# State-space scan kernel: which vector-engine operations stand behind the odd scans, and a later turn of the second half of u

## The chip, the cores and the metric

One NeuronCore of a Trainium2 chip runs the whole program. The metric is the time of one execution on the device in microseconds (us); lower is better. The engines are named as in the profile: PE (matrix), DVE (vector), ACT (scalar), POOL (GpSimd), SP (issues the transfers).

## The reference

The input is 8 rows of 1024 tokens by 128 features. Each row goes through a forward and a backward Mamba block (256 inner channels, 16 states each), a gated mix of both directions, and after that a mixture of 8 experts with top-2 routing. The part that the change touches is the Mamba block:

```python
xz = layer_norm(x) @ W_in + b_in;  xp, z = split(xz)
xp = silu(causal_dw_conv(xp)); dt, Bm, Cm = split(xp @ W_xproj)
delta = softplus(dt @ W_dt + b_dt)
u  = delta * xp                                  # "the input" of the scan
h[t] = exp(delta*A)[t] * h[t-1] + u[t] * Bm[t]   # for 256 channels x 16 states
y  = sum_n h * Cm + xp * D;  y = y * silu(z);  out = x + y @ W_out + b_out
```

## The kernel before

**Units and groups.** A row is cut into four units: forward on tokens 0 to 511 (unit 0) and 512 to 1023 (unit 1), backward on 512 to 1023 (unit 2) and 0 to 511 (unit 3). A unit has 256 x 16 = 4096 recurrences of 512 steps, which are 32 groups of 128 partitions. One group is one slot: one scan instruction of DVE (`scan`, L887) over 128x512. A row has 128 slots, the kernel 8 rows and so 1024 scans. In units 0 and 2 POOL saves each group's last value (`carry`, L467), and the scans start from zero; in units 1 and 3 the scans start from these values and POOL saves nothing. This text calls units 0 and 2 the saving units and units 1 and 3 the reading units.

**One order for all engines.** Every engine runs the same loop over slots s, and in each slot it issues what its own `step` lists. `unit(rel)` is true for the unit whose slot 0 lies at s - rel: `unit(-16)` is work for a unit done 16 slots before that unit's first scan, in slot 16 of the unit before. In DVE's step the scan comes first and the other operations of that slot directly behind it. Semaphores keep the engines in order, and ACT and PE may run one to two slots ahead of DVE.

**What a slot takes.** ACT computes the decay `da` (L668, four buffers). The factor u * Bm is made in `uB`, a 128x8x128 tile per 128 tokens and state: a round of 8 slots (`ROUNDS` = 4 rounds in a unit) needs 16 of them, of which ACT makes 12 (`times_b`, L655) and DVE 4 (`times_b`, L871, one per call). PE turns them into PSUM (`bb`, L1082), and DVE scans `da` against `bb` into `hs`, a ring of eight. POOL multiplies two groups at once by C (`two_groups`, L471, 128x1024), after the odd slot's scan. PE reduces four groups over the states (`reduce`, L1099), and the scan that reuses the ring's place waits for that (`reduced`).

**What prepares the next unit.** On its way come: `silu_x` (DVE L843), `product_dbl` (PE L1045), softplus on ACT, `softplus_residue` (POOL L444, two halves), `softplus_sum` (DVE L855), `make_delta` (DVE L860, two halves), `silu_z` (DVE L849), `make_u` (POOL L453, two halves), `turn_u` (PE L1070, two halves, the first behind `silu_z`), and `take_u` (ACT L645, two halves). Once a row PE's `turn_x2` waits for the last `take_u`. Which operands lie where matters below: `times_b`, `make_delta`, `softplus_sum` and `make_x3` (L936) read and write SBUF alone; the scan, `silu_x`, `silu_z` and `gate_y` (L896) read one operand from PSUM; POOL works in SBUF alone.

The second stage (the experts, from 2171 us on) is untouched.

Of the kernel before, what the change touches and what calls it, by code (L numbers as in the profile page):

```python
# [98 lines left out]
RSLOTS = GROUPS // ROUNDS  # L99
FIRST, LAST = -72, 124  # L100
TD = 1
# [6 lines left out]
def mamba(nc, ctx, ident, cols, mhalf, x, ln_w, ln_b, W_in, b_in, conv_w, conv_b, W_xproj, W_dt,  # L108
# [297 lines left out]
    def _(pool):  # L406
# [33 lines left out]
        def softplus_residue(b, u, half):  # L440

            pool.wait_ge(exp_ready.sem, exp_ready.at(b, u + 1))
            pool.wait_ge(back_ready.sem, back_ready.at(b, u + 1))
            nc.gpsimd.tensor_tensor(w1p[:, half, :], ex[:, half, :], w1p[:, half, :], ALU.subtract) \  # L444
                .then_inc(resid_ready.sem, 1)
# [46 lines left out]
        def step(b, s, before, after):  # L492
            unit, whole, slot = clock(b, s, before, after)
            for half in range(NH):
                if at := unit(-21 + half):
                    softplus_residue(*at, half)
                if at := unit(-18 + 2 * half):
                    make_u(*at, half)
            for c in range(NCH):
                if (row := whole(147 + GROUPS * c)) is not None:  # L500
                    sum_directions(row, c)
            if (row := whole(-71)) is not None:
                rstds_in(row)
            if (row := whole(223)) is not None:
                rstds_gated(row)
            if 0 <= s < SLOTS and s % 2 == 1:
                two_groups(b, s - 1)

        for s in range(FIRST, SLOTS):
            step(0, s, False, True)  # L510
# [8 lines left out]
    def _(act):  # L519
# [175 lines left out]
        def step(b, s, before, after):  # L695
            unit, whole, slot = clock(b, s, before, after)
            if at := slot(-2):
                decay(*at)
            for r in range(ROUNDS):
                for i in range(6):  # L700
                    if at := unit(RSLOTS * r - 9 + i):
                        per = 4 * (4 - TD)
                        for k in range(per * i // 6, per * (i + 1) // 6):
                            times_b(*at, r, k)
            if at := unit(-37):
                conv(*at, 0)
            if at := unit(-35):
                tanh_x(*at, 0)
            if at := unit(-34):
                conv(*at, 1)  # L710
            if at := unit(-32):
                tanh_x(*at, 1)
            if at := unit(-29):
                take_dbl(*at)
            if at := unit(-27):
                take_bt(*at)
                absolute(*at, 0)
            if at := unit(-26):
                rectified(*at, 0)
            if at := unit(-25):  # L720
                absolute(*at, 1)
                rectified(*at, 1)
            if at := unit(-24):
                nc.scalar.preload_act_table_set("natural_log_exp_and_others")
                softplus_exp(*at)
            if at := unit(-23):
                softplus_one(*at)
                softplus_ln(*at)
            if at := unit(-22):
                softplus_back(*at)  # L730
                gate_z(*at, 0)
            if at := unit(43):
                take_out(*at)
            if at := unit(-21):
                nc.scalar.preload_act_table_set("exp_and_others")
            if at := unit(-19):
                gate_z(*at, 1)
            if at := unit(-18):
                tanh_z(*at)
            if at := unit(-15):  # L740
                take_u(*at, 0)
            if at := unit(-13):
                take_u(*at, 1)
            for k in range(TILES // 2):
                if (row := whole(22 + 2 * k)) is not None:
                    make_x1(row, range(2 * k, 2 * k + 2))
                if (row := whole(-60 + 2 * k)) is not None:
                    make_x2(row, range(2 * k, 2 * k + 2))
            for c in range(NCH):
                if (row := whole(150 + GROUPS * c)) is not None:  # L750
                    gate(row, c)
            if (row := whole(-43)) is not None:
                evacuate_x2(row)
            if (row := whole(215)) is not None:
                take_sum(row, after)
# [15 lines left out]
    def _(dve):  # L771
# [35 lines left out]
        for d in range(2):  # L807
            for h in range(NH):
                at = 2 * d + h
# [128 lines left out]
        def step(b, s, before, after):  # L938
            unit, whole, slot = clock(b, s, before, after)
            if 0 <= s < SLOTS:  # L940
                scan(b, s)
            for r in range(ROUNDS):
                for i in range(4):
                    if at := unit(RSLOTS * r - 8 + i):
                        for k in range(TD * i, TD * (i + 1)):
                            times_b(*at, r, k)
            for half in range(NH):
                if at := unit(-36 + 3 * half):
                    if at[1] % 2 == 0:
                        fix_edge(*at, half)  # L950
                if at := unit(-34 + 3 * half):
                    silu_x(*at, half)
                if at := unit(33 + 4 * half):
                    gate_y(*at, half)
                if at := unit(-19 + half):
                    make_delta(*at, half)
            if at := unit(-21):
                softplus_sum(*at)
            if at := unit(-17):
                silu_z(*at)  # L960
            for c in range(NCH):
                if (row := whole(151 + GROUPS * c)) is not None:
                    gated_sum(row, c)
            for k in range(TILES // 2):
                if (row := whole(-76 + k)) is not None:
                    stats_in(row, range(2 * k, 2 * k + 2))
                if (row := whole(218 + k)) is not None:
                    stats_gated(row, range(2 * k, 2 * k + 2))
                if (row := whole(228 + 2 * k)) is not None:
                    normalise_sum(row, range(2 * k, 2 * k + 2))  # L970
            if s > FIRST and (row := whole(-72)) is not None:
                aggregate_in(row)
            if (row := whole(222)) is not None:
                aggregate_gated(row)
            if (row := whole(240)) is not None:
                make_x3(row)
# [11 lines left out]
    def _(pe):  # L988
# [159 lines left out]
        def step(b, s, before, after):  # L1148
            unit, whole, slot = clock(b, s, before, after)
            inside = s < SLOTS  # L1150
            if at := slot(-2):
                turn_back(*at)
            for half in range(NH):
                if at := unit(3 + 4 * half):
                    skip(*at, half)
            for m in range(RSLOTS):
                if at := unit(LAG + 3 + 4 * m):
                    reduce(at[0], RSLOTS * at[1] + m)
            for half in range(NH):
                for i, ks in enumerate(((0,), (1, 2), (3,))):  # L1160
                    if at := unit(-40 + 4 * half + i):
                        for k in ks:
                            product_x(*at, half, k)
            for half in range(NH):
                if at := unit(-32 + 2 * half):
                    product_dbl(*at, half)
            if at := unit(-28):
                turn_b(*at)
                product_delta(*at, 0)
            if at := unit(-26):  # L1170
                product_delta(*at, 1)
            for part in range(NH + 1):
                if at := unit(40 + part):
                    product_out(*at, part, inside, after)
            if at := unit(-23):
                product_z(*at, 0)
            if at := unit(-20):
                product_z(*at, 1)
            for half in range(NH):
                if at := unit(-16 + 2 * half):  # L1180
                    turn_u(*at, half)
            for c in range(NCH):
                for k in range(2):
                    if (row := whole(148 + GROUPS * c + k)) is not None:
                        products_gated(row, c, k, inside)
            if (row := whole(-44)) is not None:
                turn_x2(row)
            if (row := whole(214)) is not None:
                turn_sum(row, inside, after)
# [761 lines left out]
```

## Time and profile before

| | before |
|---|---|
| median of 3 runs | 2789.18 us (2783.96 to 2791.08) |
| the profiled execution | 2794.86 us, its span 2793.1 us |
| busy: PE, DVE, ACT, POOL | 2040.5, 2213.1, 2071.8, 1876.1 us |
| scans (first to last) | 73.5 to 2170.9 us |

Busy time is counted from an instruction's start to its end in the record, so time in which an instruction is held after its start counts as busy. "Idle" is what lies between instructions. A slot of a DVE instruction in the record begins some 0.08 us before the end of the one ahead of it, since the engine overlaps them.

### The profile page before, as it was taken

Reading aid. Unit: us, or ns where it says so; the run is one execution under the profiler, and the core shown is the slowest. Engines: PE = TensorE matmul, PEld = TensorE weight load, DVE = VectorE, ACT = ScalarE, POOL = GpSimd, SP = SyncE. Lnnn points to the kernel's source line nnn. Section 1 sums busy time; section 2 is a strip of 40 time slices with the busy share of each in tenths; the row PEclk is TensorE's granted clock in tenths of the full one; section 3 lists DMA queues with packets and bytes.
Section 4 is the critical chain, followed back from the end, with each engine's and each line's share of the span. In section 5 each row is a group of like instructions: output and inputs, shape, how many; then the busy total and the mean of one; then the engine's idle time right before and its main releaser. Section 6 shows DMA issues by size and latency. Waiting matters only on the chain. (4 is left out here: it accounts for less than half of the span.)

```text
span 2793.1 us, 41175 instructions
## 1 busy us (share of the span) xinstructions
PE 2040.5 (73%) x10777; PEld 1215.8 (44%) x10777; DVE 2213.1 (79%) x3360; ACT 2071.8 (74%) x4136; POOL 1876.1 (67%) x1436
## 2 busy tenths in 40 slices
PE   4777787778777877887787778777877524999930
PEld 2433443344344433443344444343444323999920
DVE  3888898989898989898988898888899554555753
ACT  4988898889888988888798889888987111566621
POOL 1677677767776776777677767766777355654776
PEclk8888999888998998899889989988897655999965
DMA  7322222222222222232222222222222335777832
GB/s 247 79 59 54 54 65 62 54 62 69 62 57 63 62 61 65 64 75 66 65 65 62 54 62 62 64 54 61 58 66 56 94 119 187 245 250 238 272 97 64
DMA packets 157573, 256.74 MB, mean 92 GB/s; under 512 B 24348, under 2 KB 66520, under 8 KB 157016
## 3 DMA queue, kind: packets, MB, share of 16 engines
q1 hardware_dynamic: 148888, 225.11, 29.1%
q0 software_dynamic: 8192, 16.79, 2.1%
q10 hardware_dynamic: 256, 12.06, 1.3%
q8 instruction: 101, 1.65, 0.3%
q14 instruction: 136, 1.11, 0.1%
HBM read 199.33 MB, written 66.60 MB: 95 GB/s over the span
## 5 line engine op out<-in xcount | busy, mean ns | idle before, releaser
L471 POOL TENSOR_TENSOR hs<-hs,Crep 128x1024 f32<-128x1024 f32 x512 | 1216.3, 2379 | 240.4 <-DVE hs L887 214.6
L1082 PEld LDWEIGHTS bb<-ident,uB 128*128 128x128 f32 x4096 | 521.5, 154 | 675.1 <-issue 379.6
L668 ACT ACTIVATE da<-Drep,negA 128x512 f32<-128x512 f32 x1024 | 731.4, 714 | 108.2 <-DVE hs L887 101.6
L1082 PE MATMUL bb<-ident,uB 128*128 128x128 f32 x4096 | 694.7, 303 | 109.5 <-DVE hs L887 97.2
L887 DVE TENSOR_TENSOR_SCAN hs<-da,bb 128x512 f32<-128x512 f32 x512 | 610.0, 1207 | 134.2 <-PE Y L1099 90.9
L887 DVE TENSOR_TENSOR_SCAN hs<-da,carry,bb 128x512 f32<-128x512 f32 x512 | 641.2, 1267 | 83.4 <-PE Y L1099 65.7
L655 ACT ACTIVATE uB<-uT,BT 128x256 f32<-128x256 f32 x1536 | 688.1, 497 | 0.0
L871 DVE TENSOR_SCALAR uB<-uT,BT 128x256 f32<-128x256 f32 x512 | 356.5, 697 | 3.1 <-ACT uT L645 3.1
L1099 PE MATMUL Y<-hs,red 128*32 128x512 f32 x2048 | 309.3, 660 | 12.2 <-POOL hs L471 11.8
L1027 PE MATMUL W<-x2T,Wk 128*128 128x512 f32 x512 | 259.2, 612 | 5.7 <-DVE Wk L828 5.0
L1039 PE MATMUL W<-x2T,Wz 128*128 128x512 f32 x128 | 98.2, 861 | 173.9 <-ACT fbT L676 173.9
L444 POOL TENSOR_TENSOR w1p<-ex,w1p 128x512 f32<-128x512 f32 x64 | 95.8, 1497 | 183.5 <-ACT w1p L633 183.5
L1898 PEld LDWEIGHTS Ob<-wbuf,hT 128*128 128x128 f32 x1472 | 192.0, 191 | 16.1 <-ACT hT L1576 0.2
L1898 PE MATMUL Ob<-wbuf,hT 128*128 128x128 f32 x1472 | 193.4, 274 | 0.0
L467 POOL COPY carry<-hs 128x2 f32<-128x2 f32 x256 | 47.6, 186 | 208.2 <-DVE hs L887 208.1
L1888 PE MATMUL Hb<-xhi,w1s 128*128 128x512 f32 x368 | 160.8, 438 | 0.0
L1478 POOL DMA_INDIRECT xg_scratch<-xln,slot x128 | 128.5, 1004 | 43.4 <-issue 36.0
L1045 PE MATMUL W<-xp,Wdbc 128*96 128x512 f32 x128 | 90.7, 799 | 90.5 <-DVE xp L843 90.5
L1504 POOL DMA_INDIRECT ya<-yg_scratch,slot x128 | 128.9, 1007 | 36.9 <-issue 36.9
L1570 ACT ACTIVATE xhi<-Tx 128x512 fp32r<-128x512 f32 x46 | 27.5, 599 | 125.6 <-PE Tx L1874 122.8
L1757 DVE TENSOR_TENSOR Ob<-Ob,wbuf 128x512 f32<-128x512 f32 x46 | 32.1, 698 | 108.8 <-PE Ob L1898 108.8
L1576 ACT ACTIVATE hT<-Hb,wbuf 128x512 f32<-128x512 f32 x184 | 116.3, 683 | 0.0
(192 smaller groups left out, 2876.1 us busy)
## 6 DMA issues: line engine op xcount, KB each, us to landing
Drep<-delta_scratch SPq DMA_DIRECT2D x256, 256.0 KB, 4.6
Crep<-c_scratch SPq DMA_DIRECT2D x512, 64.0 KB, 2.1
w1s<-w1tab_scratch SPq DMA_DIRECT2D x46, 512.0 KB, 4.0
wbuf<-wtab_scratch SPq DMA_DIRECT2D x46, 450.0 KB, 4.7
delta_scratch<-lg SPq DMA_DIRECT2D x64, 256.0 KB, 2.0
xtile<-xg_scratch SPq DMA_DIRECT2D x46, 256.0 KB, 3.0
yg_scratch<-ytile SPq DMA_DIRECT2D x46, 256.0 KB, 2.3
xn<-in_L_attn_x SPq DMA_DIRECT2D x8, 512.0 KB, 6.9
```

What stands on the lines that cost most here:

```text
L471: nc.gpsimd.tensor_tensor(h, h, Crep[:, r:r + 1, :].to_broadcast([P, 2, CH]), ALU.mult) \
L655: nc.scalar.activation(uB[:, r % 2, t, :, 32 * n:32 * n + 32], uT[:, u % 2, t, :].rearrange("p (g c) -> p g c", c=32), ACT.Copy, scale=BT[ ...
L668: nc.scalar.activation(da[:, s % DEEP, :], Drep[:, k, :], ACT.Exp, scale=negA[:, at:at + 1]) \
L871: nc.vector.tensor_scalar(uB[:, r % 2, t, :, 32 * n:32 * n + 32], uT[:, u % 2, t, :].rearrange("p (g c) -> p g c", c=32), BT[:, u % 2, t, ...
L887: nc.vector.tensor_tensor_scan(directed(hs[:, s % HRING, :], d), directed(da[:, s % DEEP, :], d), directed(bb[:, s % DEEP, :], d), initial ...
L1027: product = nc.tensor.matmul(W[:, half, :], Wk[:, d, k, P * half:P * half + P], x2T[:, at:at + CH], start=(k == 0), stop=(k == TAPS - 1))
L1082: last = nc.tensor.transpose(bb[:, s % DEEP, P * t:P * t + P], uB[:, r % 2, t, k, :], ident[:, :])
L1099: last = nc.tensor.matmul(Y[32 * q:32 * q + 32, half, :], red[:, :], hs[:, s % HRING, :], start=False, stop=(r == ROUNDS - 1), skip_group_ ...
L1478: nc.gpsimd.indirect_dma_start(out=xg[b], out_offset=bass.IndirectOffsetOnAxis(slot[:, b, k, t:t + 1], 0), in_=xln[:, b, t, :], in_offset= ...
L1504: nc.gpsimd.indirect_dma_start(out=ya[:, c % NF, k, j, :], out_offset=None, in_=yg[b], in_offset=bass.IndirectOffsetOnAxis(slot[:, b, k, t ...
L1888: last = nc.tensor.matmul(Hb[:, n % HB, :], w, xx[:, g % 2, :], start=(m == 0), stop=(m == 2))
L1898: last = nc.tensor.matmul(Ob[:, q, j, :], hT[:, n % HB, P * j:P * j + P], wbuf[:, k, E_W2 + DM * f:E_W2 + DM * f + DM], start=(f == 0 and ...
```

## The change

It moves instructions in the slots and adds or removes none.

- DVE's four `times_b` of a round stood one each behind scans 8r-8, 8r-7, 8r-6 and 8r-5 (counted from the unit's first slot, r the round). Now two stand behind scan 8r-9 and two behind scan 8r-7, both odd.
- `make_delta` of the second half goes from slot -18 to -17 (odd), `silu_z` from -17 to -16 (even).
- `make_u` of the second half is written one slot later on POOL, its `turn_u` on PE one slot later (-14 to -13), its `take_u` on ACT one slot later (-13 to -12).

```diff
@@ POOL step
-                if at := unit(-18 + 2 * half):
+                if at := unit(-18 + 3 * half):
                     make_u(*at, half)
@@ ACT step
-            if at := unit(-13):
+            if at := unit(-12):
                 take_u(*at, 1)
@@ DVE step
-                for i in range(4):
-                    if at := unit(RSLOTS * r - 8 + i):
-                        for k in range(TD * i, TD * (i + 1)):
+                for i in range(2):
+                    if at := unit(RSLOTS * r - 9 + 2 * i):
+                        for k in range(2 * TD * i, 2 * TD * (i + 1)):
                             times_b(*at, r, k)
...
-                if at := unit(-19 + half):
+                if at := unit(-19 + 2 * half):
                     make_delta(*at, half)
...
-            if at := unit(-17):
+            if at := unit(-16):
                 silu_z(*at)
@@ PE step
-                if at := unit(-16 + 2 * half):
+                if at := unit(-16 + 3 * half):
                     turn_u(*at, half)
```

## Rows read from the trace of the kernel before

**Rows 1.** Busy time by engine: 2000 us of scans, a reading unit, a saving unit.

```profile
core 0: us, PE busy (x) PEld busy (x) DVE busy (x) ACT busy (x) POOL busy (x), PEclk, DMA share, GB/s
60.00:2060.00 2000.00, 1552.36 (x7803) 817.60 (x7804) 1759.04 (x2027) 1738.08 (x3242) 1422.44 (x941) 0.89 0.26 64
927.07:993.69 66.62, 52.91 (x262) 26.99 (x262) 58.52 (x77) 58.49 (x110) 49.12 (x33) 0.92 0.32 75
993.70:1061.87 68.17, 51.43 (x274) 27.63 (x272) 59.45 (x74) 59.33 (x111) 48.11 (x38) 0.92 0.25 61
```

**Rows 2.** Groups by line, all: count | busy us, mean ns | idle before.

```profile
L887 DVE TENSOR_TENSOR_SCAN hs<-da,bb 128x512 f32<-128x512 f32 x512 | 610.0, 1207 | 134.2 <-PE Y L1099 90.9 <-issue 34.5 <-PE bb L1082 7.3
L871 DVE TENSOR_SCALAR uB<-uT,BT 128x256 f32<-128x256 f32 x512 | 356.5, 697 | 3.1 <-ACT uT L645 3.1
L860 DVE TENSOR_TENSOR lg<-lg,w1p 128x512 f32<-128x512 f32 x64 | 114.3, 1787 | 1.4 <-POOL w1p L444 1.3
...
L896 DVE TENSOR_TENSOR yg<-Y,sz 128x512 f32<-128x512 f32 x64 | 43.0, 672 | 3.8 <-PE Y L1099 3.8
...
L855 DVE TENSOR_TENSOR lg<-lg,rl 128x1024 f32<-128x1024 f32 x32 | 39.1, 1223 | 26.9 <-ACT lg L640 26.9
...
L471 POOL TENSOR_TENSOR hs<-hs,Crep 128x1024 f32<-128x1024 f32 x512 | 1216.3, 2379 | 240.4 <-DVE hs L887 214.6 <-POOL carry L467 2.1
```

**Rows 3.** L871 alone in the two units: busy time and count.

```profile
927.07:993.69 66.62, 8.62 (x16) 0.92 0.32 75
993.70:1061.87 68.17, 14.03 (x16) 0.92 0.25 61
```

**Rows 4.** Order of time in a saving unit: start us, us, instruction.

```profile
1013.28 1.22 DVE L887 TENSOR_TENSOR_SCAN hs<-da,bb 128x512 f32<-128x512 f32 x1
1014.41 0.33 DVE L871 TENSOR_SCALAR uB<-uT,BT 128x256 f32<-128x256 f32 x1
...
1015.79 1.67 DVE L871 TENSOR_SCALAR uB<-uT,BT 128x256 f32<-128x256 f32 x1
...
1014.67 0.18 POOL L467 COPY carry<-hs 128x2 f32<-128x2 f32 x1 [1.66 <-DVE hs L887]
1014.93 2.37 POOL L471 TENSOR_TENSOR hs<-hs,Crep 128x1024 f32<-128x1024 f32 x1
```

**Rows 5.** Order of time in a reading unit, DVE and POOL.

```profile
946.05 1.27 DVE L887 TENSOR_TENSOR_SCAN hs<-da,carry,bb 128x512 f32<-128x512 f32 x1
947.24 0.33 DVE L871 TENSOR_SCALAR uB<-uT,BT 128x256 f32<-128x256 f32 x1
...
948.67 1.28 DVE L871 TENSOR_SCALAR uB<-uT,BT 128x256 f32<-128x256 f32 x1
...
947.40 2.40 POOL L471 TENSOR_TENSOR hs<-hs,Crep 128x1024 f32<-128x1024 f32 x1 [1.91 <-DVE hs L887]
```

**Rows 6.** The only back-to-back pair: order of time, and L936's durations (ns min/median/max).

```profile
1101.37 0.37 DVE L871 TENSOR_SCALAR uB<-uT,BT 128x256 f32<-128x256 f32 x1
1101.67 2.29 DVE L936 TENSOR_TENSOR x<-tok,x 128x1024 f32<-128x1024 f32 x1
...
1101.56 1.31 POOL L453 TENSOR_TENSOR u<-lg,xp 128x512 f32<-128x512 f32 x1
...
L936 DVE TENSOR_TENSOR x<-tok,x x8: 1212/2286/2289, 569.1 to 2204.9; 128x1024 f32<-128x1024 f32 x8
```

**Rows 7.** Order of time from the second silu_x of a unit to scan 4.

```profile
1066.27 0.67 DVE L843 SCALAR_TENSOR_TENSOR xp<-th,W 128x512 f32<-128x512 f32 x1
...
1067.00 2.02 PE L1045 MATMUL W<-xp,Wdbc 128*96 128x512 f32 x2 [3.15 <-DVE xp L843]
...
1073.01 1.28 DVE L887 TENSOR_TENSOR_SCAN hs<-da,carry,bb 128x512 f32<-128x512 f32 x1 [3.19 <-PE Y L1099]
```

**Rows 8.** Busy time by engine in two stretches of that saving unit (columns as in rows 1).

```profile
1007.35:1043.50 36.15, 25.19 (x145) 14.64 (x146) 29.72 (x30) 36.06 (x64) 25.81 (x20) 0.91 0.08 30
1043.50:1069.10 25.60, 19.99 (x100) 9.81 (x99) 25.60 (x43) 20.32 (x40) 19.84 (x16) 0.93 0.46 103
```

## The prediction

> **What bounds the kernel now.** I read the busy time by engine first, then the groups by line, then DVE and POOL side by side in order of time. The scans take 2097 us of the 2793, and in them DVE is busy 88% and ACT 87% [rows 1]; no engine is full, so a unit of some 67 us is bound by DVE in one stretch and by ACT in another. That shows when a unit is cut in two [rows 8]: for 36 us ACT has no gap (36.06 of 36.15 us) while DVE idles 6.4; in the next 25.6 us DVE is busy all the time, and ACT only 20.3. What DVE saves in the first stretch (slots 6 to 21) gives little; what it saves or loses in the second (slots 22 to 2) counts in full.
>
> Much of DVE's busy time is no work. `times_b` takes 0.33 us behind one scan and 1.67 behind the next [rows 4]; the mean is 697 ns [rows 2]. The long one started at 1015.79 and ended at 1017.46, and POOL's `two_groups` ended at 1017.30, so it ended about 0.15 us after POOL let go. An SBUF-only operation of DVE is held while POOL works. In all 512 x (0.697 - 0.33) = 188 us are lost in L871, and in `make_delta`, at 1787 ns against 672 for an operation of its size that reads PSUM (L896), 64 x 1.115 = 71 us [rows 2]. `two_groups` starts right after an odd scan and runs 2.38 us, over the even scan's end: the operations behind even scans are held.
>
> The Trainium skill has this as a rule (SBUF — State Buffer, "Who interferes with whom"): VectorE in a two-port mode or with two SBUF inputs and GpSimd share a pair of ports, whoever issues first has it for the whole instruction, and the other fully blocks. The rows of the two engines agree, with that 0.15 us of release.
>
> **The change, part by part.** Nothing is added or removed; only waits move.
>
> *First operation behind an odd scan.* It starts 0.08 us before the scan's end and is through in 0.33 us [rows 4, 5], whatever POOL has been released to do. I cost it at nothing while POOL was idle. For POOL the delay is small: `two_groups` took 2.40 us behind such an operation, mean 2.379 [rows 2, 5].
>
> *Second operation behind the same odd scan.* This is what the trace does not show for `times_b`: it would start some 0.25 us after the first (0.33 less the 0.08 of overlap). In a reading unit POOL has nothing to save, and `two_groups` starts 0.16 us after the first operation does (947.40 against 947.24) [rows 5], while the first runs and ahead of the second. The nearest row is the one place with two SBUF-only operations in a row [rows 6]: `times_b` at 1101.37, POOL's `make_u` at 1101.56 (0.19 us later), `make_x3` at 1101.67. `make_x3` took 2.29 us where the same size free takes 1.22 (L855) [rows 2], and POOL's operation took 1.31 and so was hardly held; the median of the eight is 2286 ns. POOL came in between the two, and the second waited its whole length. So the price is between nothing (it slips in ahead of POOL) and the whole of `two_groups`: POOL ends 0.16 + 2.40 = 2.56 us after the first one's start, release 0.15, so 2.71 instead of 0.25 + 0.33 = 0.58: 2.13 us. I take 2.13, since the row has the same order and a like lead. There are 8 such places in a reading unit (slots 1, 7, 9, 15, 17, 23, 25, 31); in unit 1 POOL is at other work once, so 7.5: +16.0 us.
>
> In a saving unit POOL first saves the carry: `two_groups` starts 0.52 us after the first operation (1014.93 against 1014.41) [rows 4], when the second has begun. Only the 0.18 us copy can come between. Cost near nothing, as long as POOL is idle at the odd scan.
>
> *POOL's backlog in saving units.* Copy and `two_groups` repeat every 2.6 us, two scans without anything between take 2 x 1.13. Over three such pairs DVE gains up to 1.1 us on POOL, and then the first operation is held that long. Between 0 and 1.1 at each of 8 places; with the other work in between I take 0.25 each: 2.0 us.
>
> *Slot 15.* `make_delta` of the second half leaves slot 14, saving its mean wait of 1.1 us, and comes as a third SBUF-only operation behind scan 15. POOL is late there, with `make_u` of the first half (1.3 us) [rows 6] still to do: one operation is held by what runs, the next by what was waiting. I take 1.9 us in a saving unit and 1.2 in a reading one (its second operation is already counted above); bounds 0 and 4.
>
> *Waits removed.* `times_b`: 188 us over 32 units, 5.9 us each; the two units of [rows 3] show 8.62 - 16 x 0.33 = 3.3 (reading) and 8.7 (saving), and the mean of these is 6.0. With 1.1 of `make_delta`: 7.0 us.
>
> *The later turn of u.* `make_u` keeps its place in POOL's order, since slots -16 and -15 both lie between the same two `two_groups`. PE's `turn_u` of the first half waits for `silu_z` one slot later, but `bb` for the next two scans is made by then, and the reductions queued behind it are not wanted for three slots. `take_u` one slot later still lies three slots ahead of the first `times_b`. Once a row PE's `turn_x2` now waits for a `take_u` of the same slot, and ACT's next evacuation for that: bounds 0 and 1.1 us, I take 0.5, 4 us in all. SP's queue issues nothing new and is passed by nothing.
>
> **The sum.** Reading unit: -7.0 + 16.0 + 1.2 = +10.2 us of DVE. Of the 8.1 us that DVE idled there (66.62 - 58.52) [rows 1], some 3 are the chain from `silu_x` through PE to scan 4, 6.1 us long (1066.27 + 0.67 to 1073.01) with its idle of 3.19 [rows 7]; that chain stays and starts later. Of the other 5, the new waits fill those that stand behind them: I take 3.0 (bounds 0 and 6, where part of the chain is filled too). Net +7.2. Saving unit: -7.0 + 2.0 + 1.9 = -3.1, as the waits removed in ACT's stretch and the new ones at slot 15 roughly cancel there; bounds -4.5 and -1. With 16 units of each: 115 - 50 + 4 = +69 us. The profiled execution took 2794.9 us, its span 2793.1; +69 gives 2864. It lay 5.7 above the median of the runs, so against the median 2789.2 I say 2858. Bounds: 16 x (4.2 - 4.5) = -5 and 16 x (10.2 - 1) + 9 = +156.
>
> **The rivals.**
>
> *Both operations get through ahead of POOL*, on the other side. For it: no semaphore wait stands between the two `times_b`, while one stands before `make_x3`; DVE might keep the ports. Against it: all the medians of [rows 6]. Then reading units lose nothing and gain about 2.3 us, those of slots 22 to 1; the rest is covered by ACT. With saving units at -3.1: 16 x 5.4 = -86, about 2703. Chance 0.14.
>
> *The lockout comes, but is paid out of idle time.* DVE's waits grow as above, but 6 us of idle time in a reading unit vanish (net +4.2), and the saving units gain 4.5: 16 x -0.3 = -5, about 2784 (2765 to 2800), on the edge between faster and no change. It decides against me if the places held are those where DVE waited for `reduced` or for ACT anyway. Against it: slots 23, 25, 31 and 1 lie in the stretch where DVE never idles [rows 8]. Chance 0.14.
>
> *POOL gets in between in saving units too*, because the copy delays the second operation past 0.5 us. Then up to 16 x 8 x 2.1 = 270 more, less some 5 us of idle per unit (80): about 3050. The 0.52 us lead speaks against it. Chance 0.05.
>
> The Trainium skill's rule on the same page and section, that issue order and not the shape of the operations decides who blocks, speaks against the change in reading units, where POOL's start is the earlier one; by that rule taken for each instruction the sum is the one above, and taken as if both `times_b` were one issue it would be the first rival's 2703. The trace agrees with it for single operations [rows 4, 5].
>
> **How the numbers follow.** My case, +25 to +140 us (2815 to 2930), has 0.67. Leaving out the first and third rival (0.19) gives 2770 to 2925. A change within 0.3% (8 us) can't be told from none. Faster: 0.14 and a little under half of the second rival's 0.14, 0.20. Same: 0.08. Slower: 0.67 and 0.05, 0.72.
>
> **What would show it.** In the profile of the changed kernel L871's durations fall in two heaps: half of those in reading units' pairs at about 2.4 to 2.5 us, the saving ones mostly 0.33, so a total of some 16 x (16 x 0.33 + 16) + 16 x (16 x 0.33 + 3) = 470 us instead of 356.5. Reading units last about 74 us, saving ones about 63. `two_groups` keeps 2.38 us. L860's total falls by some 20 us. If L871's total falls to near 200, the first rival holds; if it is above 700, the third.

## The result

| | before | after |
|---|---|---|
| median | 2790.13 us (2783.96 to 2798.3, 4 runs) | 2873.49 us (2873.17 to 2878.14, 4 runs) |
| span of the profiled execution | 2793.1 us | 2871.7 us |
| busy: PE, DVE, ACT, POOL | 2040.5, 2213.1, 2071.8, 1876.1 us | 2058.3, 2292.5, 2067.5, 1872.6 us |

The change makes the kernel slower: ratio 1.0304, 95% interval 1.029 to 1.0319, some 83 us. The forecast was 2858 us, 2770 to 2925.

The profile after, groups by line (count | busy us, mean ns | idle before), against [rows 2]:

```profile
L887 DVE TENSOR_TENSOR_SCAN hs<-da,bb 128x512 f32<-128x512 f32 x512 | 603.1, 1206 | 152.5 <-PE Y L1099 87.8 <-issue 34.1 <-PE bb L1082 23.3
L871 DVE TENSOR_SCALAR uB<-uT,BT 128x256 f32<-128x256 f32 x512 | 440.9, 902 | 3.1 <-ACT uT L645 3.1
L860 DVE TENSOR_TENSOR lg<-lg,w1p 128x512 f32<-128x512 f32 x64 | 97.1, 1518 | 1.3 <-POOL w1p L444 1.3
...
L471 POOL TENSOR_TENSOR hs<-hs,Crep 128x1024 f32<-128x1024 f32 x512 | 1225.8, 2398 | 339.7 <-DVE hs L887 318.0 <-POOL carry L467 2.1
```

The same 512 instructions of L871 have a mean of 902 ns where it was 697, 105 us more (the busy time, 440.9 against 356.5, counts the overlap of two in a row once). POOL works as long as before; ahead of `two_groups` it waits 99 us longer, for scans (and 32 less ahead of the carry's copies, 175.9 against 208.2). So DVE is held and POOL waits for what DVE then does late.

One reading unit and one saving unit, the same ones of the same row as in [rows 1] and [rows 3]; first all engines, then L871 alone:

```profile
core 0: us, PE busy (x) PEld busy (x) DVE busy (x) ACT busy (x) POOL busy (x), PEclk, DMA share, GB/s
...
955.19:1029.07 73.88, 54.31 (x267) 28.58 (x267) 70.33 (x75) 59.48 (x111) 49.05 (x32) 0.91 0.31 71
1029.08:1093.90 64.82, 50.57 (x268) 28.23 (x267) 50.86 (x75) 57.21 (x108) 47.54 (x37) 0.87 0.23 58
```

```profile
955.19:1029.07 73.88, 19.57 (x16) 0.91 0.31 71
1029.08:1093.90 64.82, 6.01 (x17) 0.87 0.23 58
```

The reading unit went from 66.6 to 73.9 us, the saving one from 68.2 to 64.8: the two halves of the sum have opposite signs. In the reading unit DVE is now busy for 70.3 of 73.9 us, of which L871 has 19.6 (8.6 before). In the saving one L871 fell from 14.0 to 6.0, close to 16 pieces of work without any wait (16 x 0.33 = 5.3; the seventeenth counted there is the end of the reading unit's last one). The granted clock of PE does not explain the loss: it was 0.92 before and 0.91 after in that reading unit.

The first scans of all units, in rows 2 to 7, give the means used from here on: reading units 66.7 us before and 74.4 after, saving units 66.2 before and 63.7 after.

And the pair itself, in order of time (start us, us), first in that reading unit, then in the saving one:

```profile
971.96 2.71 DVE L871 TENSOR_SCALAR uB<-uT,BT 128x256 f32<-128x256 f32 x2
...
972.12 2.40 POOL L471 TENSOR_TENSOR hs<-hs,Crep 128x1024 f32<-128x1024 f32 x1 [0.58 <-DVE hs L887]
```

```profile
1043.43 0.59 DVE L871 TENSOR_SCALAR uB<-uT,BT 128x256 f32<-128x256 f32 x2
...
1043.68 0.19 POOL L467 COPY carry<-hs 128x2 f32<-128x2 f32 x1 [0.19 <-DVE hs L887]
1043.94 2.37 POOL L471 TENSOR_TENSOR hs<-hs,Crep 128x1024 f32<-128x1024 f32 x1
```

The two `times_b` (merged into one row, x2) take 2.71 us where POOL starts 0.16 us after the first, and 0.59 us where POOL's `two_groups` starts 0.51 us after it. They end at 974.67, 0.15 us after POOL's 974.52.

The same holds for all 253 pairs behind a scan in the profiled execution. In 134 of them one of POOL's long operations starts after the first `times_b` and ahead of the second (109 times `two_groups`, 25 times `make_u`), and the second took over 1 us each time. In the other 119 it never did.

### The profile page after: what moved, and what is told of

It is laid out like the page before. It is cut to its first block and busy times, and to the rows that moved or that the text cites. A ratio compares the mean times of both kernels' runs of the same rounds, so it can differ in the third digit from the quotient of the medians.

```text
span 2871.7 us, 41175 instructions
## 1 busy us (share of the span) xinstructions
PE 2058.3 (72%) x10777; PEld 1241.4 (43%) x10777; DVE 2292.5 (80%) x3360; ACT 2067.5 (72%) x4136; POOL 1872.6 (65%) x1436
## 5 line engine op out<-in xcount | busy, mean ns | idle before, releaser
L471 POOL TENSOR_TENSOR hs<-hs,Crep 128x1024 f32<-128x1024 f32 x512 | 1225.8, 2398 | 339.7 <-DVE hs L887 318.0
L1082 PEld LDWEIGHTS bb<-ident,uB 128*128 128x128 f32 x4096 | 542.1, 158 | 647.3 <-issue 347.7
L887 DVE TENSOR_TENSOR_SCAN hs<-da,bb 128x512 f32<-128x512 f32 x512 | 603.1, 1206 | 152.5 <-PE Y L1099 87.8
L887 DVE TENSOR_TENSOR_SCAN hs<-da,carry,bb 128x512 f32<-128x512 f32 x512 | 628.8, 1261 | 60.3 <-PE Y L1099 54.0
L871 DVE TENSOR_SCALAR uB<-uT,BT 128x256 f32<-128x256 f32 x512 | 440.9, 902 | 3.1 <-ACT uT L645 3.1
L467 POOL COPY carry<-hs 128x2 f32<-128x2 f32 x256 | 49.4, 193 | 175.9 <-DVE hs L887 172.7
L1070 PE MATMUL W<-ident,u 128*128 128x128 f32 x256 | 53.6, 346 | 153.6 <-DVE sz L849 153.6
L1045 PE MATMUL W<-xp,Wdbc 128*96 128x512 f32 x128 | 83.9, 744 | 93.1 <-DVE xp L843 93.1
L1070 PEld LDWEIGHTS W<-ident,u 128*128 128x128 f32 x256 | 35.3, 175 | 201.6 <-issue 191.3
```

The lines of the kernel that those rows point to most:

```text
L471: nc.gpsimd.tensor_tensor(h, h, Crep[:, r:r + 1, :].to_broadcast([P, 2, CH]), ALU.mult) \
L871: nc.vector.tensor_scalar(uB[:, r % 2, t, :, 32 * n:32 * n + 32], uT[:, u % 2, t, :].rearrange("p (g c) -> p g c", c=32), BT[:, u % 2, t, ...
L887: nc.vector.tensor_tensor_scan(directed(hs[:, s % HRING, :], d), directed(da[:, s % DEEP, :], d), directed(bb[:, s % DEEP, :], d), initial ...
L1082: last = nc.tensor.transpose(bb[:, s % DEEP, P * t:P * t + P], uB[:, r % 2, t, k, :], ident[:, :])
```

## The experiments

All ratios are to the kernel before, on the same chip. The last column counts DVE's `times_b` over 2.2 us in the profiled execution, of 512.

| kernel | median us | ratio (95%) | reading, saving unit us | over 2.2 us |
|---|---|---|---|---|
| before | 2790 to 2794 | 1 | 66.7, 66.2 | 23 |
| the change | 2873.5 | 1.0304 (1.029 to 1.0319) | 74.4, 63.7 | 109 |
| E1 times_b alone | 2864.2 | 1.0242 (1.0225 to 1.026) | 74.3, 63.1 | 118 |
| E2 the rest alone | 2798.6 | 1.0013 (1.0003 to 1.0022) | 66.7, 66.6 | 26 |
| E3 POOL waits, reading units | 2712.6 | 0.9712 (0.9695 to 0.9728) | 63.9, 63.8 | 7 |
| E4 one behind each odd scan | 2796.6 | 1.0011 (0.9999 to 1.0023) | 68.2, 65.5 | 33 |
| E6 one pair a round | 2740.0 | 0.9805 (0.9779 to 0.9832) | 65.5, 64.0 | 41 |
| E8 spare copy | 2733.1 | 0.9787 (0.9763 to 0.9811) | 64.2, 64.1 | 1 |
| E5 POOL waits everywhere | 2703.1 | 0.9692 (0.9658 to 0.9726) | 63.4, 63.6 | 7 |
| E7 E5's wait, u as before | 2698.6 | 0.9653 (0.9623 to 0.9683) | 63.8, 63.3 | 11 |

The theory: in reading units `two_groups` gets in between the two `times_b`, by the order of the starts, and the second waits for it. The rival: the later `silu_z` and the later second half of u make PE and ACT wait.

**E1 and E2: the change cut in two.** E1 is the kernel before with this edit alone, E2 all the others without it:

```diff
-                for i in range(4):
-                    if at := unit(RSLOTS * r - 8 + i):
-                        for k in range(TD * i, TD * (i + 1)):
+                for i in range(2):
+                    if at := unit(RSLOTS * r - 9 + 2 * i):
+                        for k in range(2 * TD * i, 2 * TD * (i + 1)):
                             times_b(*at, r, k)
```

> The kernel before with only the times_b part of the change: two behind scan 8r-9 and two behind 8r-7; make_delta, silu_z, make_u, turn_u, take_u stay. Lockout theory (POOL's two_groups gets in between the two times_b of a reading unit): it holds all of the loss, so 2855 to 2895 us, some 7.5 of L871 per reading unit near 2.4 us. Rival (the later silu_z and later half of u make PE and ACT wait): without them the kernel is no slower than before, 2700 to 2795 us.

> The kernel with only the other part: make_delta of the second half, silu_z, make_u, turn_u and take_u moved, the times_b single behind scans 8r-8 to 8r-5 as before. Lockout theory: no pair of SBUF-only operations but one (times_b cannot stand before make_delta at slot 15), so 2750 to 2800 us, a little faster by the wait of make_delta. Rival (later u chain): 2830 us or more.

Measured: 2864.2 and 2798.6 us. Some 70 of the 83 us come with `times_b` alone. The other part alone is worth +0.13% (4 us), an interval that only just leaves 1 out. The two make 74 of the 83; the rest shows only when both are there. In E2, `make_delta` gained (mean 1440 ns against 1787) and L871 lost (752 against 697): the second half's `make_delta` behind scan 15 put `times_b` of slot 16 in front of a busy POOL. The rival's signs are there in the changed kernel, and by themselves they cost next to nothing:

```profile
PE W L1070 <- DVE sz L849: 153.6, 32, 8.3
```

(who waits <- for what: us in all, times, longest.) That is the changed kernel from 60 to 2172 us. From 60 to 2060 us the same wait was 45.4 us before, 143.5 in the changed kernel and 113.0 in E2, whose time is that of before to 0.13%.

**E3: the cause taken away.** This is the changed kernel, but in reading units POOL waits, ahead of `two_groups`, until the pair behind the same scan is done:

```diff
             pool.wait_ge(h_ready.sem, h_ready.at(b, s + 2))
+            if behind and u % 2 == 1:
+                pool.wait_ge(ubd_ready.sem, ubd_ready.at(*behind))
...
+                behind = None
+                for r in range(ROUNDS):
+                    for i in range(2):
+                        if at := unit(RSLOTS * r - 9 + 2 * i):
+                            behind = (at[0], 4 * (ROUNDS * at[1] + r) + 2 * (i + 1))
+                two_groups(b, s - 1, behind)
```

> The changed kernel, with POOL's two_groups in reading units waiting also until the times_b pair behind the same odd scan is done (a semaphore wait, no work added), so that it starts some 0.4 us later. Lockout theory: L871 falls to near 0.33 us at nearly all places, reading units go from 74.4 to 64 to 67 us, the total to 2690 to 2760 us. Rival (later u chain or PE and ACT lateness costs the time): reading units stay above 71 us, total 2840 us or more; an added wait can't make it faster.

Measured: 2712.6 us, 161 below the changed kernel with one wait more and nothing less. The reading unit, DVE and POOL in order of time (the scan is L894 here, `times_b` L878, `two_groups` L473):

```profile
912.07 2.45 DVE L894 TENSOR_TENSOR_SCAN hs<-da,carry,bb 128x512 f32<-128x512 f32 x2 [1.06 <-PE Y L1106]
914.44 0.59 DVE L878 TENSOR_SCALAR uB<-uT,BT 128x256 f32<-128x256 f32 x2
914.94 1.27 DVE L894 TENSOR_TENSOR_SCAN hs<-da,carry,bb 128x512 f32<-128x512 f32 x1
...
915.10 2.37 POOL L473 TENSOR_TENSOR hs<-hs,Crep 128x1024 f32<-128x1024 f32 x1 [1.65 <-DVE uB L878]
```

The pair takes 0.59 us as in a saving unit; POOL starts 0.66 us after the first and still takes 2.37. POOL waits 0.5 us longer at each place so that DVE does not wait 2.1. Not all holds went: `times_b` keeps a mean of 494 ns, above the 0.33 us that was expected at nearly all places. The most of that is at slot 15, where `make_u` still comes in between, and at slot 31, where seven pairs meet a `two_groups` of the slots before.

**E4: never two in a row.** The changed kernel, with one `times_b` behind each odd scan:

```diff
+                for i in range(4):
+                    if at := unit(RSLOTS * r - 11 + 2 * i):
+                        for k in range(TD * i, TD * (i + 1)):
                             times_b(*at, r, k)
```

> The changed kernel with its times_b spread one each behind the odd scans 8r-11, 8r-9, 8r-7 and 8r-5, never two in a row. Lockout theory: each is through in 0.33 us before POOL reads, in both kinds of unit, so L871 totals 170 to 220 us and the kernel takes 2680 to 2760 us, faster than both. Rival (later u chain): 2840 us or more. Possible trouble for both: the first of a unit, at slot 21, needs the take_u of slot 20, on an engine that is late there; that costs up to 1 us a unit.

Measured: 2796.6 us. This missed the expectation by 36 us and more, L871 makes 342 us where 170 to 220 were expected, and the trouble was not where the expectation had put it. The waits name it:

```profile
L871 DVE TENSOR_SCALAR uB<-uT,BT 128x256 f32<-128x256 f32 x512 | 342.0, 669 | 127.5 <-PE bb L1082 124.3 <-ACT uT L645 3.1
```

The first of a round now stands behind scan 8r-11, three slots earlier than in the kernel before and two earlier than in the changed one. It overwrites a `uB` buffer that PE reads until it has made `bb` for slot 8r-9, two slots on: `times_b` now waits 124 us in all for PE's transposes (`b_made`), 76 times, with every scan queued behind it, and by the time it starts `two_groups` is often under way. These first ones take 1.41 us in the mean, the other three of a round 0.43. The wait was in the code, and the expectation did not count it. E4 says nothing against the theory (0.43 us is near the free 0.33), but it does not confirm it either: it is another wait in the place of the one removed.

**E6: half the dose.** The changed kernel, with one pair a round instead of two:

```diff
-                for i in range(2):
+                for i in range(3):
                     if at := unit(RSLOTS * r - 9 + 2 * i):
-                        for k in range(2 * TD * i, 2 * TD * (i + 1)):
+                        for k in range(TD * i, TD * (i + 1 + (i == 2))):
                             times_b(*at, r, k)
```

> A dose test: the changed kernel with its four times_b of a round as one behind scan 8r-9, one behind 8r-7 and two behind 8r-5, so half as many second operations (4 instead of 8 in a reading unit). Lockout theory: L871 shows 4 of 16 near 2.4 us in reading units; their net price was (74.4 - 63.9) / 7.5 = 1.4 us each between the changed kernel and the one in which POOL waits, and two of the four places (slots 3 and 11) lie ahead of a wait of DVE, so reading units at 66 to 70 us and a total of 2745 to 2810. If the number of locked-out operations does not matter (an engine other than DVE sets the loss) it stays at 2850 or more.

Measured: 2740.0 us, 5 under the range given; reading units 65.5 us, also under. 41 locked-out ones instead of 109, and 27 us over E3 instead of 161: the loss falls with their number, and faster than in proportion. The trace shows why. Of the 41, 16 stand at slot 3, where they cost little: DVE would wait ahead of scan 4 anyway, and that gap is 0.1 us in the mean of a reading unit where E3 has 2.2. At slot 11 only one of 16 was held, at slot 19 all 16, and at slot 27 half of them.

**E8: order alone.** The changed kernel again. There is no wait for DVE; POOL does what it does in saving units, a copy of two values (to a tile nobody reads), ahead of `two_groups`:

```diff
+            else:
+                pool.sem_inc(pool_ticks.sem, 1)
+                last = CH - 1 if direction == 0 else 0
+                nc.gpsimd.tensor_copy(spare[:, :], h[:, :, last]).then_inc(spare_saved.sem, 1)
+                pool.wait_ge(spare_saved.sem, spare_saved.at(b, (GROUPS * (u // 2) + g) // 2 + 1))
```

> The changed kernel with POOL doing in reading units too a copy of two values (into a spare tile that nothing reads) and its wait ahead of two_groups, as the saving units do; nothing waits for the vector engine's pair. Lockout theory, by order of starts: two_groups now starts some 0.5 us after the first times_b in all units, behind the second's start, and the locked-out ones vanish though POOL does 16 x 0.19 us more work in a reading unit: 2700 to 2740 us. If it is something else in reading units (reading the carry, the direction) the loss stays, 2850 or more.

Measured: 2733.1 us: 140 us gained by adding 256 instructions. In a reading unit (L878 is `times_b`, L478 `two_groups`):

```profile
915.23 0.59 DVE L878 TENSOR_SCALAR uB<-uT,BT 128x256 f32<-128x256 f32 x2
...
915.49 0.19 POOL L474 COPY spare<-hs 128x2 f32<-128x2 f32 x1 [1.18 <-DVE hs L894]
915.75 2.38 POOL L478 TENSOR_TENSOR hs<-hs,Crep 128x1024 f32<-128x1024 f32 x1
```

`two_groups` starts 0.52 us after the first `times_b` and the pair takes 0.59. So it is neither the carry that these units read nor their scans; it is whether `two_groups` starts ahead of the second `times_b`. In E8's profile it never does.

**E5 and E7: the best versions.** E5 is the changed kernel with the wait in all units, directly ahead of `two_groups`, and at slot 15 for `make_delta` as well; E7 has that wait for the pair and the whole chain of u as before.

```diff
+            if behind:
+                pool.wait_ge(ubd_ready.sem, ubd_ready.at(*behind))
+            if delta:
+                pool.wait_ge(delta_ready.sem, delta_ready.at(*delta))
             nc.gpsimd.tensor_tensor(h, h, Crep[:, r:r + 1, :].to_broadcast([P, 2, CH]), ALU.mult)
```

> The changed kernel with the wait for the times_b pair ahead of two_groups in every unit, and at slot 15 also for the second half's make_delta. Lockout theory: slot 15 loses its remaining hold of make_delta where two_groups is next; both kinds of unit at 62 to 64 us, 2685 to 2715 us. If ACT and PE bind once the lockouts are gone, no more than 5 us below the kernel in which POOL waits in reading units alone (2712.6).

> As the kernel in which POOL waits for the pair in every unit, but with make_delta, silu_z, make_u, turn_u and take_u where the kernel before has them (no wait for make_delta). If the later turn of u is worth what its own run said (nothing, 2798.6 against 2794.3), this is within 12 us of the version with it: 2690 to 2725. If the later turn of u helps only once the lockouts are gone, this one is slower by 15 us or more; if the later u chain costs, faster by that.

Measured: 2703.1 and 2698.6 us, ratios 0.9692 and 0.9653 with intervals that overlap. Both beat the kernel before by some 3%, 170 us and more below the change. With the lockouts gone, the later turn of u gains nothing either; E5, which has it, is 4.5 us the slower. The comparisons without and with it point one way: +4 us (before and E2), +9 (E1 and the change, each against its own runs of the kernel before, with intervals that lie apart) and +4.5 (E7 and E5; E5 has a wait more as well). So it seems to cost a few microseconds. E5 is 9 us under E3 by the medians, though their ratios (0.9692, 0.9658 to 0.9726, and 0.9712) don't tell them apart.

## Why the prediction was right

*The second operation behind an odd scan: +2.13 us in reading units.* Right, to the hundredth: 2.71 us for the pair was the sum of POOL's lead, its length and the 0.15 us of release [rows 4, 5], and 2.71 was measured in the pair shown, 2.70 in the median of the reading units. The step that had to be chosen, whether POOL gets in between two instructions of the same kind with no semaphore between them, went the way of the nearest row, that of `make_x3` [rows 6]. E1 shows that these pairs bring the loss, E3 and E8 that it is the order of the starts.

*7.5 such places a unit.* 109 of 512 instructions took over 2.2 us, all in reading units, 6.8 for each of the 16. Slot 25 counts in half of the units, as forecast. The rest of the difference is slot 15, where only 7 of 16 are among them: in the others POOL's `make_u` (1.34 us) comes in between the two `times_b`, the second takes 1.36 us, and `two_groups` then holds `make_delta` for up to 2.84.

*First operation: nothing.* Right while POOL is idle: the free ones took 0.32 to 0.33 us. Behind scans 1 and 31 of a reading unit, where POOL is late, the first was held 0.33 us in the mean, which the sum did not have. POOL was held a little more than I gave it, `two_groups` going from 2379 to 2398 ns; that is 10 us of POOL, which had idle time.

*Waits removed: 7.0 us in each unit.* This was a mean over both kinds. Before, L871 was held 4.3 us in a reading unit and 7.6 in a saving one, and the second `make_delta` 1.8 and 0.8: so 6.1 and 8.4 could go. The sum also put at nothing that `make_x3`, behind the one pair before the change, is free after it: 1.21 us instead of 2.29 in 6 of the 8 rows, 6 us in all.

*Reading units: +7.2 us.* It was 74.4 - 66.7 = +7.7. DVE's durations grew by 11.0 us a unit, where the sum had 10.2. The gaps of DVE (those ahead of the next unit's first scan counted with them) fell from 7.0 to 3.8 us, so 3.1 where it had 3.0; the last 0.2 us are more overlap between instructions.

*Saving units: -3.1 us.* It was 63.7 - 66.2 = -2.5, and the number came near by luck: three terms were off and cancel. More waits were there to remove, 8.4 us instead of 7.0. POOL's backlog, put at 2.0 us a unit, cost 0.5: DVE's other work gave POOL time to catch up before nearly every pair, and outside slot 15 only slot 23 shows a hold. Against that, a good part of what was removed did not come back as time: DVE's durations fell by 6.2 us a unit, its gaps rose by 3.4 (8.4 to 11.8), and 0.3 less overlap makes the -2.5. The largest growth is in the gap ahead of `softplus_sum` at slot 11, where DVE waits for ACT's logarithm: 0.98 us before, 2.76 after. That is the cover by ACT that [rows 8] show, which I had let cancel against slot 15.

*Slot 15.* 1.9 us in a saving unit: measured 1.5 (held time behind scan 15). In a reading unit 1.2 besides the second operation: 3.3 in all less 2.13, 1.2. There in order of time, DVE and then POOL, after:

```profile
990.48 1.87 DVE L871 TENSOR_SCALAR uB<-uT,BT 128x256 f32<-128x256 f32 x2
992.27 2.83 DVE L860 TENSOR_TENSOR lg<-lg,w1p 128x512 f32<-128x512 f32 x1
...
990.86 1.34 POOL L453 TENSOR_TENSOR u<-lg,xp 128x512 f32<-128x512 f32 x1
992.15 2.40 POOL L471 TENSOR_TENSOR hs<-hs,Crep 128x1024 f32<-128x1024 f32 x1
```

DVE loses its turn twice: `make_u` gets in between the two `times_b`, and `two_groups` in between the second of them and `make_delta`.

*The later turn of u: 4 us.* E2 bounds it: 2798.6 against 2794.3 us, with one wait of `make_delta` saved and one of `times_b` gained. The other comparisons above give 4.5 and 9, so the 4 has the right sign and size, as far as differences this small can be told.

*The sum.* 16 x 7.7 - 16 x 2.5 = +83, which is what was measured (2873.5 - 2790.1). I had +69, since each kind of unit was taken half a microsecond too well. The mechanism and the main term (16.0 us a reading unit) are borne out; that both kinds of unit came within 0.6 us is in part luck, as the terms above show. L871's total was forecast at 470 us and its 512 durations (x 902 ns) make 462; L860's was to fall by some 20 us and fell by 17.

*The rivals.* The first, both operations through ahead of POOL at 2703 us, is what E3, E5, E7 and E8 make true, at 2699 to 2733; its size was well judged, but without the added wait or copy POOL did get in between. The second needed 6 us of idle time to vanish in a reading unit; 3.1 did, and 3.8 were left. The third did not come: in saving units the pair took 0.59 us in the median, though the copy starts as the second operation does (0.25 and 0.24 us after the first).

The Trainium skill's rule (SBUF — State Buffer, "Who interferes with whom") is that issue order and not the operations' shape decides who blocks. The trace agrees, with the rule taken for each instruction and not for the pair: 2.71 against 0.59 us for the same pair, with POOL's start at 0.16 or 0.51 us.

## What to carry to other kernels

Two VectorE instructions in a row that work in SBUF alone are not one turn against GpSimd: where GpSimd's long instruction, released by the same event, started in between (109 times here), the second waited for all of it (2.1 us). "Place it where the other engine is about to start" is not safe; make the long one wait for the short ones with a semaphore, which cost GpSimd 0.5 us a time and gave 161 us. And look at every kind of iteration: here half of them gained from the change, the other half lost three times as much, and a mean over both would have hidden the cause.

## What the runs showed of the hardware that was not expected

Adding a 0.19 us copy on GpSimd ahead of its 2.38 us operation, with its own semaphore and no other edit, made the changed kernel 140 us faster, from 2873.5 to 2733.1. The expectation of E8 said as much; nothing in the profile of the kernel before shows it directly.

GpSimd's own instruction is longer by only 0.02 to 0.03 us (2.39 to 2.40 against 2.37) when it starts while a 0.33 us `times_b` of VectorE is under way. When it starts while `make_delta` (0.68 us) is under way, 31 times in E3, it takes 2.70. Both are what was left of VectorE's instruction (0.17 and 0.47 us), less some 0.15. Whichever starts second pays by what is left of the other, so the price is small for the long one and large for the short one.
